# Sixteen late LayerNorm pairs: the statistics moved from VectorE to ScalarE, the scaling fused and moved within the iteration

## The chip, the cores and the metric

One Trainium2 chip; the program runs on 1 core. The metric is the device time of one execution in microseconds (us), as the median of several runs. The kernel before takes 3057.74 us (median of 3 runs, 3051.87 to 3058.26).

## What is computed

The input is 16 sequences of 256 tokens with 128 channels, float32. First an "adaLN" block with a wavelet branch, then four transformer layers. Cut to what matters here:

```python
h = _layernorm(x) * (1 + ca) + sa
x = x + ga * layer_norm(h + wavelet_and_attention(h), gamma, beta)   # the first late norm, k = 0
h = _layernorm(x) * (1 + cb) + sb                                   # the second, k = 1
x = x + gb * ffn(h)
...
def ffn(x):                     # 4 layers, 16 heads of 64, 4 key/value heads, 8 experts, 2 per token
    for l in range(4):
        x = clip(x + attention(rms(x, ln1_w[l])))
        x = clip(x + moe(rms(x, ln2_w[l])))
    return x
```

Both late norms subtract a row's mean over the 128 channels and divide by the root of its variance plus 1e-05. `ca, sa, ga, cb, sb, gb` are per sequence and per channel.

## The kernel before

The tokens of a sequence are two tiles of 128 rows. A prologue (about the first 165 us) does the first norm and the wavelet branch for all sequences. Then one loop runs over 64 iterations, `it = layer * 16 + sequence`, with one more ahead (-1) and one behind. The order of work in an iteration is written out by hand for each of the five engines, with eight numbered places in it, and the engines signal each other through semaphores. Attention runs in groups `q` of four heads, q = 0 to 3: VectorE (DVE) masks scores and takes their maximum (`mask_and_max`), ScalarE (ACT) exponentiates, DVE inverts the sums (`invert`), GpSimd (POOL) multiplies (`normalise`, L1422), TensorE (PE) turns the probabilities (L859) and weighs the values, and after the fourth group projects the heads out (`project_out`, L939). DVE then updates x (`update_x`, L1773, L1776). For the next iteration's queries and keys, DVE multiplies by the cosines and sines (`rope`, L1736, units 0 to 2 after place 3 and units 3 to 4 after place 6), two transfers on SyncE's queue exchange halves (`turn_halves`, L701), and POOL adds the halves (`rope_adds`, L1437).

The mixture of experts runs for eight sequences at a time, in half steps put at the places by a table. From iteration 9 on, nearly every place holds a half step. SyncE (SP) then also issues the tiles' transfers: `begin` for the first two tile sets (in iteration 8 at place 6), `tile_set` at odd places (L651, L653, L663, L675).

**The late norms.** For sequence s and norm k the parts are `norm_statistics` on DVE (L1675 sum, L1676 mean, L1677 subtraction, two L1679 sums of squares), `norm_root` on POOL (L1370, a power of -1/2) and `norm_apply` on DVE (two L1691, one L1694; for k = 0 also L1698, which adds the original x). `norm_apply(s, 0)` counts `x1_ready`, `norm_apply(s, 1)` counts `x_started`. Iteration `it` = -1 to 13 holds the second norm of sequence it+2 and the first norm of sequence it+3. On DVE the statistics of the second norm stand after `invert(it-1, 3)`, its scaling after `invert(it, 0)`; the statistics of the first norm stand after `mask_and_max(it, 1)`, its scaling after `invert(it, 1)`, just ahead of `rope(it+1, units 0 to 2)`. On POOL `norm_root(it+2, 1)` follows `normalise(it-1, 3)`, and `norm_root(it+3, 0)` stands ahead of `normalise(it, 0)`.

**SP's part.** `late_x` is a ring of three sequences. `keep_x1(s)` writes x1 of a sequence out of it, once `x1_ready` allows. `load_late(s)` (two transfers at L525) fills a place of the ring, and waits until the sequence that lay there is out of use:

```python
sp.wait_ge(sem("x_started"), s - LATE_RING + 1)    # what load_late(s) waits for, besides x1_stored
```

SP issues in this order: `keep_x1(it+2)` at the start of the iteration, `turn_halves(it+1, units 0 to 2)` at place 3, `load_late(it+5)` at place 4 (iterations 0 to 10), `tile_set` at odd places, `begin(0)` at place 6 of iteration 8, `turn_halves(it+1, units 3 to 4)` at place 6. A wait on SP holds all that follows on SP.

## Time and profile before

| | |
|---|---|
| median of 3 runs | 3057.74 us (3051.87 to 3058.26) |
| the profiled execution | 3056.16 us |
| its span in the trace | 3053.9 us |
| mean granted TensorE clock, share of full speed | 0.928 |
| DVE busy | 2470.2 us (81%) |
| PE busy | 2578.7 us (84%) |
| ACT busy | 1961.5 us (64%) |
| POOL busy | 1874.9 us (61%) |

The span is the time from the first to the last instruction in the trace; the execution's own time lies 2.3 us above it. Busy shares are averages over the whole span. The late norms run only between 112 and 750 us, so what bounds them is read from the stretches of iterations -1 to 13.

### The profile page before, as it was taken

How to read it: one execution, taken by the hardware profiler on the slowest of the kernel's cores; microseconds unless marked ns; L12 is line 12 of the kernel's file. 1: busy time of each engine (PE TensorE's matmuls, PEld its weight loads, DVE VectorE, ACT ScalarE, POOL GpSimd, SP SyncE). 2: the span in 40 equal slices, each digit the busy share in tenths (PEclk: the TensorE clock that was granted, in tenths of full speed). 3: DMA queues.
4: the chain of work that ended last, by engine and by line, in shares of the span. 5: the costliest groups of instructions: out<-in, count | busy, mean ns of one | idle time of the engine just before them, and what ended most of it. 6: DMA issues, size and time to landing. Idle time of an engine off the chain costs nothing.

```text
span 3053.9 us, 66599 instructions
## 1 busy us (share of the span) xinstructions
PE 2578.7 (84%) x20342; PEld 2057.5 (67%) x20342; DVE 2470.2 (81%) x8431; ACT 1961.5 (64%) x6799; POOL 1874.9 (61%) x1701
## 2 busy tenths in 40 slices
PE   2267878889889998999899989999899988998772
PEld 2255656677677776777677767777677767777661
DVE  8888888788788887888788888888888878887553
ACT  2056666667767776777677766777667766777420
POOL 1146665555676777777676766666666666666334
PEclk7579898999999999999899999999999999999865
DMA  9612222566376645665466625553455524552684
GB/s 353 241 40 87 87 85 94 191 210 218 121 228 199 204 152 168 201 220 183 157 200 210 197 86 196 174 166 120 151 183 185 173 97 152 188 184 89 211 272 120
DMA packets 295870, 518.81 MB, mean 170 GB/s; under 512 B 40736, under 2 KB 166224, under 8 KB 295136
## 3 DMA queue, kind: packets, MB, share of 16 engines
q1 hardware_dynamic: 279136, 480.97, 47.3%
q0 software_dynamic: 16384, 33.59, 3.5%
q8 instruction: 168, 2.75, 0.4%
q14 instruction: 182, 1.49, 0.2%
HBM read 323.79 MB, written 106.73 MB: 141 GB/s over the span
## 4 chain that ended last, share of the span: by engine, by line
PE 45%; DVE 18%; POOL 13%; ACT 8%; DMA 6%; SPq 5%; issue 4%; POOLq 0%; DVEq 0%; ACTq 0%
PE psum L859 9%; PE psum L833 7%; POOL arena L1422 7%; PE psum L939 6%; DMA arena<-arena 5%; PE psum L880 5%; POOL arena L1437 4%; ACT arena L1157 4%; PE psum L989 2%; SPq L625 2%; PE psum L882 2%; DVE arena L1736 2%; PE psum L928 2%; PE psum L999 1%; PE psum L990 1%
## 5 line engine op out<-in xcount | busy, mean ns | idle before, releaser
L1157 ACT ACTIVATE arena<-arena 128x128 f32<-128x128 f32 (+1 forms) x2048 | 902.0, 446 | 27.1 <-DVE arena L1757 27.1
L1422 POOL TENSOR_TENSOR arena<-arena 128x512 f32<-128x512 f32 (+1 forms) x512 | 748.7, 1482 | 198.5 <-DVE arena L1763 188.7
L1166 ACT COPY arena<-psum 128x512 f32<-128x512 f32 x768 | 432.9, 589 | 425.2 <-PE psum L859 423.4
L1437 POOL TENSOR_TENSOR arena<-arena 128x512 f32<-128x512 f32 x320 | 401.9, 1281 | 342.2 <-DMA arena<-arena 342.0
L859 PE MATMUL psum<-arena 128*128 128x128 f32 x3072 | 473.3, 291 | 148.7 <-POOL arena L1422 134.1
L859 PEld LDWEIGHTS psum<-arena 128*128 128x128 f32 x3072 | 360.1, 148 | 252.5 <-POOL arena L1422 173.5
L833 PE MATMUL psum<-arena 64*128 64x128 f32 (+1 forms) x4096 | 479.5, 358 | 59.6 <-DVE arena L1773 28.6
L1757 DVE CUSTOM_DVE_ANT_0 arena<-psum,arena 128x256 f32<-128x256 f32 x1024 | 429.8, 420 | 0.0
L1736 DVE TENSOR_TENSOR arena<-psum,arena 128x512 f32<-128x512 f32 x640 | 399.1, 682 | 37.0 <-PE psum L921 35.4
L1157 ACT ACTIVATION_READ_ACCUMULATOR arena<-arena 128x1 f32 x2048 | 390.6, 191 | 0.0
L833 PEld LDWEIGHTS psum<-arena 64*128 64x128 f32 x4096 | 303.1, 194 | 123.7 <-issue 56.2
L880 PE MATMUL psum<-arena 128*64 128x256 f32 x2048 | 340.5, 412 | 24.4 <-DVE xT_lo L1860 24.2
L1755 DVE CUSTOM_DVE_ANT_0 arena<-psum,arena 128x128 f32<-128x128 f32 x1024 | 292.5, 286 | 33.8 <-PE psum L833 33.3
L1413 POOL DMA_INDIRECT rows_in<-arena x256 | 257.4, 1006 | 79.4 <-issue 68.9
L1767 DVE COPY arena<-psum 128x512 f32<-128x512 f32 x256 | 176.7, 690 | 109.2 <-PE psum L882 108.3
L939 PE MATMUL psum<-arena 128*128 128x128 f32 x2048 | 239.6, 275 | 0.8 <-issue 0.8
L939 PEld LDWEIGHTS psum<-arena 128*128 128x128 f32 x2048 | 233.7, 192 | 3.8 <-issue 3.7
L919 PE MATMUL psum<-h_hi,wqk_hi 128*128 128x256 f32 x640 | 203.5, 318 | 28.2 <-DVE arena L1757 26.8
L1387 POOL DMA_INDIRECT arena<-rows_out,arena x192 | 189.4, 986 | 51.9 <-issue 51.9
L882 PEld LDWEIGHTS psum<-arena 128*64 128x64 f32 x2048 | 150.2, 140 | 79.0 <-issue 5.9
L882 PE MATMUL psum<-arena 128*64 128x128 f32 x2048 | 201.7, 275 | 0.0
L921 PE MATMUL psum<-h_lo,wqk_hi 128*128 128x256 f32 x640 | 184.9, 289 | 0.0
(207 smaller groups left out, 5548.4 us busy)
## 6 DMA issues: line engine op xcount, KB each, us to landing
gu<-gu_kept SPq DMA_DIRECT2D x320, 512.0 KB
wd<-wd_kept SPq DMA_DIRECT2D x320, 256.0 KB
arena<-arena SPq DMA_DIRECT2D x128, 384.0 KB
arena<-arena SPq DMA_DIRECT2D x128, 256.0 KB
arena<-rows_in SPq DMA_DIRECT2D x320, 64.0 KB
rows_out<-arena SPq DMA_DIRECT2D x320, 64.0 KB
rows_in<-arena SPq DMA_DIRECT2D x34, 512.0 KB, 7.8
rows_out<-arena SPq DMA_DIRECT2D x34, 512.0 KB, 13.4
```

Source lines behind the costliest of these rows:

```text
L833: return T.matmul(psum[:, s_bank(("head", it, q, i)), cols], QKT[par][r, 2 + 2 * q + i // 2, rows * P:(rows + 1) * P], QKT[par][r, q // 2, ...
L859: mm = T.transpose(psum[:, t_bank(key), j * P:(j + 1) * P], probs[:, q, head, tile * P:(tile + 1) * P], ident)
L880: return T.matmul(psum[r, bank, c0:c0 + S], v[:, 0, kv], pt[:, 0:S], start=True, stop=False, skip_group_check=True)
L882: return T.matmul(psum[r, bank, c0 + P:c0 + S], v[:, 1, kv], pt[:, S:S + P], start=False, stop=True, skip_group_check=True)
L939: mm = T.matmul(psum[:, s_bank(("out", it)), t * P:(t + 1) * P], oT[:, c, t * P:(t + 1) * P], wo[:, c, :], start=(c == 0), stop=(c == NH / ...
L1157: ins = A.activation(a, a, ACT.Exp, bias=negmax[:, q, k:k + 1], scale=-1.0, accum_out=rowsum[:, q, k:k + 1])
L1166: A.copy(turned[:, 4 * P * i:4 * P * (i + 1)], psum[:, t_bank(key), :]).then_inc(sem("t_free"), 1)
L1422: ins = G.tensor_tensor(a, a, r[:, :, t:t + 1].broadcast_to([P, 4, P * (t + 1)]), ALU.mult)
L1437: G.tensor_tensor(keys_and_queries(it, u), keys_and_queries(it, u), turned_part[:, u, :], ALU.add) \
L1736: return V.tensor_tensor(dst.rearrange("p (i s) -> p i s", i=2), psum[:, s_bank(("qk", it, u)), :].rearrange("p (i s) -> p i s", i=2), tab ...
L1755: V.tensor_tensor_reduce(probs[:, q, i, 0:P], psum[:, s_bank(key), 0:P], mask[:, P:2 * P], -SCALE, 3.0e38, ALU.add, ALU.min, negmax[:, q, ...
L1757: V.tensor_tensor_reduce(probs[:, q, i, P:3 * P], psum[:, s_bank(key), P:3 * P], mask, -SCALE, 3.0e38, ALU.add, ALU.min, negmax[:, q, 2 * ...
```

## The change

- The statistics are taken on ACT: two activations sum x times -1/128 into `norm_mean` (the negative mean), two more sum the squares of x plus that into `norm_var`. On ACT `norm_statistics(it+2, 1)` stands between `copy_probs(it, 0)` and `copy_logits(it-1)`, and `norm_statistics(it+3, 0)` between `copy_probs(it, 1)` and `copy_ranks(it-1)`. The three of the prologue follow the eight copies there.
- `norm_root` on POOL becomes two instructions (variance times 1/128 plus 1e-05, then the power). Both of an iteration now follow `normalise(it, 2)`.
- `norm_apply` on DVE becomes four fused operations: twice (x + negative mean) times coefficient, twice that times the root plus the other coefficient; for k = 0 the addition of the original x remains. The first norm, now of sequence it+2, is scaled after `invert(it, 0)`; the second, of sequence it+2 as well, at the end of the iteration, after place 7.
- `keep_x1(it+2)` on SP moves to place 4, ahead of `load_late(it+5)`.

```diff
--- before.py
+++ after.py
@@ -709,8 +709,6 @@
             load_late(LATE_RING + 1)
             for it in range(NIT):
                 l, s = it // B, it % B
-                if it + 2 < B:
-                    keep_x1(it + 2)
                 if it - 1 in PIECES:
                     store_piece(it - 1)
                 if it in PIECES:
@@ -734,6 +732,8 @@
                         begin(it // HB)
                     if p == 3 and it + 1 < NIT:
                         turn_halves(it + 1, range(N_QK1))
+                    if p == 4 and it + 2 < B:
+                        keep_x1(it + 2)
                     if p == 4 and it + 2 + LATE_RING < B:
                         load_late(it + 2 + LATE_RING)
                     if p == 6 and it == HB:
@@ -1141,6 +1141,31 @@
                 A.copy(x[:, ST * b:ST * b + ST, :].rearrange("p a b -> p (a b)"),
                        psum[:, [0, 1, 6, 7][b % 4], 0:S]).then_inc(sem("yt_copied"), 1)
 
+            def norm_statistics(s, k):
+
+                src = late_x[:, s % LATE_RING] if k else x[:, seq_tiles(s), :]
+                if k:
+                    act.wait_ge(sem("x1_ready"), s + 1)
+                    at_least(act, "x_started", s)
+                else:
+                    at_least(act, "x1_ready", s)
+                    if s < LATE:
+                        act.wait_ge(sem("yt_copied"), s + 1)
+                    else:
+                        t_was_read(act, ("late", (s - LATE) // 2))
+                for t in range(ST):
+                    ins = A.activation(norm_junk[:, k, t, :], src[:, t, :], ACT.Identity, scale=-1.0 / C,
+                                       accum_out=norm_mean[:, k, t:t + 1])
+                ins.then_inc(sem("norm_mean"), 1)
+                act.wait_ge(sem("norm_mean"), 2 * s + k + 1)
+                for t in range(ST):
+                    ins = A.activation(norm_junk[:, k, t, :], src[:, t, :], ACT.Square, bias=norm_mean[:, k, t:t + 1],
+                                       accum_out=norm_var[:, k, t:t + 1])
+                ins.then_inc(sem("norm_var"), 1)
+
+            for s, k in ((0, 0), (0, 1), (1, 0)):
+                norm_statistics(s, k)
+
             def copy_late(k):
 
                 t_is_full(act, ("late", k))
@@ -1319,6 +1344,8 @@
                 place_end(it, 4)
                 if now:
                     copy_probs(it, 0)
+                if it + 2 < B:
+                    norm_statistics(it + 2, 1)
                 if old:
                     copy_logits(it - 1)
                 place(it, 5)
@@ -1331,6 +1358,8 @@
                     share_out(it - 1)
                 if now:
                     copy_probs(it, 1)
+                if it + 3 < B:
+                    norm_statistics(it + 3, 0)
                 if old:
                     copy_ranks(it - 1)
                 if now:
@@ -1367,7 +1396,10 @@
             def norm_root(s, k):
 
                 pool.wait_ge(sem("norm_var"), 2 * s + k + 1)
-                G.tensor_tensor(norm_rstd[:, k, :], norm_var[:, k, :], minus_half[:, 0:ST], ALU.pow) \
+                G.tensor_scalar(norm_rstd[:, k, :], norm_var[:, k, :], 1.0 / C, EPS, ALU.mult, ALU.add) \
+                    .then_inc(sem("norm_safe"), 1)
+                pool.wait_ge(sem("norm_safe"), 2 * s + k + 1)
+                G.tensor_tensor(norm_rstd[:, k, :], norm_rstd[:, k, :], minus_half[:, 0:ST], ALU.pow) \
                     .then_inc(sem("norm_root"), 1)
 
             norm_root(0, 0)
@@ -1441,14 +1473,10 @@
                 now, coming, old = 0 <= it < NIT, it + 1 < NIT, it >= 1
                 if old:
                     normalise(it - 1, 3)
-                if it + 2 < B:
-                    norm_root(it + 2, 1)
                 if it >= 2:
                     scatter(it - 2)
                 if coming:
                     root(it + 1)
-                if now and it + 3 < B:
-                    norm_root(it + 3, 0)
                 if now:
                     normalise(it, 0)
                 if old:
@@ -1460,10 +1488,12 @@
                     gather(it + 2)
                 if coming:
                     rope_adds(it + 1, range(N_QK1))
-                if it == -1:
+                if now:
+                    normalise(it, 2)
+                if it + 2 < B:
+                    norm_root(it + 2, 1)
+                if it + 3 < B:
                     norm_root(it + 3, 0)
-                if now:
-                    normalise(it, 2)
                 if B <= it + 2 < NIT and (it + 2) % HB == 0:
                     gather(it + 2)
                 if coming:
@@ -1664,22 +1694,6 @@
             synthesise(low1[0], 0, syn[0], S // 2, syn[0])
             V.memset(done_flags[:, 3:4], 0.0).then_inc(sem("syn_ready"), 1)
 
-            def norm_statistics(s, k):
-
-                xs = x[:, seq_tiles(s), :]
-                src = late_x[:, s % LATE_RING] if k else xs
-                if k == 0 and s < LATE:
-                    dve.wait_ge(sem("yt_copied"), s + 1)
-                if k == 0 and s >= LATE:
-                    t_was_read(dve, ("late", (s - LATE) // 2))
-                step(V.tensor_reduce(norm_mean[:, k, :], src, AX, ALU.add))
-                step(V.tensor_scalar(norm_mean[:, k, :], norm_mean[:, k, :], 1.0 / C, None, ALU.mult))
-                step(V.tensor_tensor(xs, src, per_row(norm_mean[:, k, :]), ALU.subtract))
-                for t in range(ST):
-                    ins = V.tensor_tensor_reduce(norm_junk[:, k, t, :], xs[:, t, :], xs[:, t, :], 1.0 / C, EPS,
-                                                 ALU.mult, ALU.add, norm_var[:, k, t:t + 1])
-                ins.then_inc(sem("norm_var"), 1)
-
             def norm_apply(s, k):
 
                 xs = x[:, seq_tiles(s), :]
@@ -1687,11 +1701,14 @@
                 if k == 0:
                     dve.wait_ge(sem(f"late_in{s % LATE_RING}"), 32 * (s // LATE_RING + 1))
                 dve.wait_ge(sem("norm_root"), 2 * s + k + 1)
+                src = late_x[:, s % LATE_RING] if k else xs
                 for t in range(ST):
-                    ins = V.scalar_tensor_tensor(xs[:, t, :], xs[:, t, :], norm_rstd[:, k, t:t + 1], coeff[:, 2 * k, :],
-                                                 ALU.mult, ALU.mult)
+                    ins = V.scalar_tensor_tensor(xs[:, t, :], src[:, t, :], norm_mean[:, k, t:t + 1], coeff[:, 2 * k, :],
+                                                 ALU.add, ALU.mult)
                 step(ins)
-                ins = V.tensor_tensor(xs, xs, coeff[:, 2 * k + 1:2 * k + 2, :].broadcast_to([P, ST, C]), ALU.add)
+                for t in range(ST):
+                    ins = V.scalar_tensor_tensor(xs[:, t, :], xs[:, t, :], norm_rstd[:, k, t:t + 1],
+                                                 coeff[:, 2 * k + 1, :], ALU.mult, ALU.add)
                 if k == 0:
                     step(ins)
                     xr = late_x[:, s % LATE_RING]
@@ -1701,7 +1718,6 @@
                     ins.then_inc(sem("x_started"), 1)
 
             for s, k in ((0, 0), (0, 1), (1, 0)):
-                norm_statistics(s, k)
                 norm_apply(s, k)
 
             def second_half(it):
@@ -1897,21 +1913,17 @@
                 if old:
                     copy_o(it - 1, 2)
                     invert(it - 1, 3)
-                if it + 2 < B:
-                    norm_statistics(it + 2, 1)
                 if coming and it + 1 >= B:
                     combine(it + 1)
                 place(it, 1)
                 if now:
                     mask_and_max(it, 1)
-                if now and it + 3 < B:
-                    norm_statistics(it + 3, 0)
                 if old:
                     copy_o(it - 1, 3)
                 if now:
                     invert(it, 0)
-                if it + 2 < B:
-                    norm_apply(it + 2, 1)
+                if now and it + 2 < B:
+                    norm_apply(it + 2, 0)
                 if now:
                     second_half(it)
                 if now and it % HB == HB - 1:
@@ -1926,8 +1938,6 @@
                 if now:
                     mask_and_max(it, 2)
                     invert(it, 1)
-                if now and it + 3 < B:
-                    norm_apply(it + 3, 0)
                 place(it, 3)
                 if coming:
                     rope(it + 1, range(N_QK1))
@@ -1948,9 +1958,9 @@
                 if old:
                     route(it - 1)
                 place(it, 7)
+                if it + 2 < B:
+                    norm_apply(it + 2, 1)
                 if it == -1:
-                    norm_statistics(it + 3, 0)
-                    norm_apply(it + 3, 0)
                     second_half(it)
 
             def finish(s):
```

How the rows stand on two queues shows what stands behind which wait. First SyncE, iteration 0, from the first exchange to the second. L701 is `turn_halves` (64x1536 for units 0 to 2, 64x1024 for units 3 to 4), `x_kept` is `keep_x1`, and `norm_kept` and `in_L_attn_x` are the two transfers of `load_late(5)`. Before:

```order
L701 DMA arena<-arena 64x1536 [waits s_free]
L701 DMA arena<-arena 64x1536
L525 DMA arena<-norm_kept 128x512 [waits x_started,x1_stored]
L525 DMA arena<-in_L_attn_x 128x2x128
L701 DMA arena<-arena 64x1024 [waits s_free]
L701 DMA arena<-arena 64x1024
L525 DMA x_kept<-arena 128x256 [waits x1_ready]
```

and with the change:

```order
L701 DMA arena<-arena 64x1536 [waits s_free]
L701 DMA arena<-arena 64x1536
L525 DMA x_kept<-arena 128x256 [waits x1_ready]
L525 DMA arena<-norm_kept 128x512 [waits x_started,x1_stored]
L525 DMA arena<-in_L_attn_x 128x2x128
L701 DMA arena<-arena 64x1024 [waits s_free]
L701 DMA arena<-arena 64x1024
```

`keep_x1` now stands ahead of `load_late` in the same iteration; the wait for `x_started` stood ahead of the second exchange before and does so still, but what counts `x_started` now stands at the end of DVE's iteration.

Then POOL, iteration 1, from the adds of units 0 to 2 on. Before (L1437 is `rope_adds`, L1422 `normalise`, L1370 `norm_root`):

```order
L1437 TENSOR_TENSOR arena<-arena 128x512 [waits turned_in0]
L1437 TENSOR_TENSOR arena<-arena 128x512 x2
L1422 TENSOR_TENSOR arena<-arena 128x4x128 [waits rinv_ready]
L1422 TENSOR_TENSOR arena<-arena 128x4x256
L1437 TENSOR_TENSOR arena<-arena 128x512 [waits turned_in3]
L1437 TENSOR_TENSOR arena<-arena 128x512
L1422 TENSOR_TENSOR arena<-arena 128x4x128 [waits rinv_ready]
L1422 TENSOR_TENSOR arena<-arena 128x4x256
L1370 TENSOR_TENSOR arena<-arena 128x2 [waits norm_var]
```

and with the change, whose lines have other numbers (L1469 `rope_adds`, L1454 `normalise`, L1399 and L1402 `norm_root`):

```order
L1469 TENSOR_TENSOR arena<-arena 128x512 [waits turned_in0]
L1469 TENSOR_TENSOR arena<-arena 128x512 x2
L1454 TENSOR_TENSOR arena<-arena 128x4x128 [waits rinv_ready]
L1454 TENSOR_TENSOR arena<-arena 128x4x256
L1399 TENSOR_SCALAR arena<-arena 128x2 [waits norm_var]
L1402 TENSOR_TENSOR arena<-arena 128x2 [waits norm_safe]
L1399 TENSOR_SCALAR arena<-arena 128x2 [waits norm_var]
L1402 TENSOR_TENSOR arena<-arena 128x2 [waits norm_safe]
L1469 TENSOR_TENSOR arena<-arena 128x512 [waits turned_in3]
L1469 TENSOR_TENSOR arena<-arena 128x512
```

Four small instructions now stand between `normalise(it, 2)` and the second `rope_adds`, with `normalise(it, 3)` behind that.

Last DVE with the change, iteration 2, from `invert(2, 0)` (L1779) on: L1706, L1710 and L1715 are the scaling of the first norm of sequence 4, L1789 and L1792 `update_x(1)`:

```order
L1779 RECIPROCAL arena<-arena 128x8 [waits exp_done]
L1706 SCALAR_TENSOR_TENSOR arena<-arena 128x128 [waits norm_root,late_in1]
L1706 SCALAR_TENSOR_TENSOR arena<-arena 128x128
L1710 SCALAR_TENSOR_TENSOR arena<-arena 128x128 [waits dve_step]
L1710 SCALAR_TENSOR_TENSOR arena<-arena 128x128
L1715 TENSOR_TENSOR arena<-arena 128x256 [waits dve_step]
L1789 TENSOR_TENSOR arena<-arena,psum 128x256 [waits s_full,x1_ready]
L1792 TENSOR_SCALAR arena<-arena 128x256 [waits s_free]
```

Two scalings and one addition stood there before (L1691 twice, L1694), for the second norm; now there are four fused operations and the addition, for the first.

## Rows read from the trace of the kernel before

**Rows 1.** Engines' busy time, share of the span, instructions, whole execution

```profile
PE 2578.7 (84%) x20342; PEld 2057.5 (67%) x20342; DVE 2470.2 (81%) x8431; ACT 1961.5 (64%) x6799; POOL 1874.9 (61%) x1701
```

**Rows 2.** Stretches, iterations 3 and 11: length, busy PE PEld DVE ACT POOL, clock, DMA, GB/s

```profile
287.20:329.00 41.80, 33.23 (x259) 25.53 (x259) 36.10 (x126) 26.52 (x98) 27.02 (x25) 0.92 0.23 80
643.40:692.00 48.60, 43.02 (x353) 34.95 (x352) 40.64 (x142) 33.15 (x114) 27.41 (x25) 1.00 0.65 213
```

**Rows 3.** Chain that ended last, iteration 3: start, duration, what

```profile
304.16 1.28 DVE arena L1691 x2
...
307.50 1.94 DVE arena L1698
```

**Rows 4.** The same chain in iteration 2

```profile
264.07 0.49 DVE arena L1691 x2
...
265.04 1.16 DVE arena L1698
...
268.15 0.47 issue
```

**Rows 5.** POOL in order of time, iterations 2, 3 and 8: start, duration, line

```profile
277.72 2.90 POOL L1422 TENSOR_TENSOR arena<-arena 128x512 f32<-128x512 f32 x2
...
298.44 2.89 POOL L1422 TENSOR_TENSOR arena<-arena 128x512 f32<-128x512 f32 x2
...
320.78 2.89 POOL L1422 TENSOR_TENSOR arena<-arena 128x512 f32<-128x512 f32 x2
324.42 2.50 POOL L1437 TENSOR_TENSOR arena<-arena 128x512 f32<-128x512 f32 x2 [0.75 <-DMA arena<-arena]
328.95 2.90 POOL L1422 TENSOR_TENSOR arena<-arena 128x512 f32<-128x512 f32 x2 [2.04 <-DVE arena L1763]
...
528.88 2.89 POOL L1422 TENSOR_TENSOR arena<-arena 128x512 f32<-128x512 f32 x2
```

**Rows 6.** SP's queue in order of time, iteration 3

```profile
314.38 0.53 SPq L525 DMA_DIRECT2D arena<-norm_kept  x1
314.96 0.76 SPq L525 DMA_DIRECT2D arena<-in_L_attn_x  x1
321.45 1.11 SPq L701 DMA_DIRECT2D arena<-arena  x2
```

**Rows 7.** POOL's groups by form, 112 to 750 us: busy, mean ns, idle before

```profile
L1370 POOL TENSOR_TENSOR arena<-arena 128x2 f32<-128x2 f32 x32 | 22.3, 698 | 125.1 <-DVE arena L1679 125.1
...
L1393 POOL TENSOR_SCALAR arena<-arena 128x2 f32<-128x2 f32 x14 | 3.7, 268 | 3.8 <-ACT arena L1180 3.6
```

**Rows 8.** DVE in order of time, iteration 3, ahead of update_x

```profile
299.40 0.42 DVE L1773 TENSOR_TENSOR arena<-arena,psum 128x256 f32<-128x256 f32 x1 [2.58 <-PE psum L939]
```

**Rows 9.** ACT in order of time, iteration 3, an activation that accumulates

```profile
293.18 0.31 ACT L1180 ACTIVATE arena<-arena 128x128 f32<-128x128 f32 x1
```

**Rows 10.** Chain that ended last, iteration 12: the statistics

```profile
691.88 0.29 DVE arena L1675
...
695.17 0.51 DVE arena L1679 x4
```

**Rows 11.** SP's queue in order of time, iterations 8 and 9

```profile
523.07 0.76 SPq L525 DMA_DIRECT2D arena<-in_L_attn_x  x1
...
532.97 1.11 SPq L701 DMA_DIRECT2D arena<-arena  x2
...
576.51 0.35 SPq L651 DMA_DIRECT2D arena<-rows_in  x1
...
581.97 1.40 SPq L675 DMA_DIRECT2D rows_out<-arena  x2
```

**Rows 12.** DVE, then POOL in order of time, end of iteration 9

```profile
588.18 0.69 DVE L1867 TENSOR_TENSOR arena<-arena,psum 128x512 f32<-128x512 f32 x1
...
594.88 2.90 POOL L1422 TENSOR_TENSOR arena<-arena 128x512 f32<-128x512 f32 x2 [4.43 <-DVE arena L1763]
```

**Rows 13.** DVE in order of time, prologue

```profile
144.61 2.56 DVE L1691 SCALAR_TENSOR_TENSOR arena<-arena 128x128 f32<-128x128 f32 x2 [4.33 <-POOL arena L1370]
```

More of the change, by code:

```diff
@@ L1462, in _ @@
                     rope_adds(it + 1, range(N_QK1))
-                if it == -1:
-                    norm_root(it + 3, 0)
                 if now:
                     normalise(it, 2)
+                if it + 2 < B:
+                    norm_root(it + 2, 1)
+                if it + 3 < B:
+                    norm_root(it + 3, 0)
                 if B <= it + 2 < NIT and (it + 2) % HB == 0:
```

## The prediction, made before the changed kernel was run

> **What bounds the kernel now.** I began with the busy times [rows 1]: PE 84%, DVE 81%, ACT 64%. Averages over the whole span don't say what the late norms cost, since those run only up to 750 us. So I read the stretches from one `normalise(it, 3)` to the next [rows 2]. Iteration 3 takes 41.8 us with PE busy for 33.2 and DVE for 36.1: neither is full, a chain through several engines sets the length. Iteration 11, with expert work at nearly every place, takes 48.6 us with PE busy for 43.0.
>
> Then the chain that ended last. In the light iterations it runs from `normalise(it-1, 3)` through `project_out`, `update_x`, `rope`, the exchange of halves, `rope_adds` and `normalise(it, 2)` back to `normalise(it, 3)`. The scaling of the first norm lies on it, just ahead of `rope`: in iteration 3 from 304.16 to 309.44, 5.3 us, its operations slow because POOL runs beside them (two L1691 in 1.28, one addition in 1.94) [rows 3]; in iteration 2 from 264.07 to 266.20, 2.1 us (0.49 for the two) [rows 4]. Last come the queues: what SP and POOL do between `normalise(it, 2)` and `normalise(it, 3)` [rows 5, 6], since the change moves a signal that SP waits for.
>
> The second half of an iteration, from `normalise(it, 2)` to `normalise(it, 3)`, now takes 328.95 - 320.78 = 8.2 us in iteration 3, and 287.20 - 277.72 = 9.5 in iteration 2 [rows 2, 5]: the ends of the seven, and I take 9.1 for their mean. `rope_adds` ends at 326.92, 2.04 us ahead of `normalise(3, 3)`, which waits for the inversion [rows 5]. That 2.04 is all the slack there is behind SP's second exchange.
>
> **The change, part by part.** Sums are made against the profiled execution, 3056.16 us; it lies 1.6 us below the median, inside the spread of the runs, and I add nothing for that. About 0.2% (6 us) is what a measurement of this kernel can tell from no change.
>
> *Statistics to ACT.* Five DVE instructions per norm go, four accumulating activations come. One takes 0.31 [rows 9], so a norm costs ACT 1.2 to 1.5 us. They stand ahead of copies for which ACT waits on PE anyway, at 64% busy [rows 1]: 0, at most 1 per iteration if that cover fails. The DVE time saved is off the chain in light iterations, where DVE waits for PE at 299.40 [rows 8].
>
> *Scaling of the first norm to behind `invert(it, 0)`.* Two pairs and an addition now stand where a pair and an addition stood. DVE had 2.58 us idle there before `update_x` [rows 8], POOL's next `normalise` begins only at 298.44 [rows 5], so the second pair's 0.5 is covered: 0. At POOL-contended prices the group costs 1.28 + 1.28 + 1.94 = 4.5 [rows 3], against some 1.0 now: 3.5 - 2.58 = 0.9 on the path, the upper bound. The Trainium skill ("SBUF — State Buffer", Who interferes with whom) has it that a DVE instruction with two SBUF inputs and a POOL instruction that reads SBUF lock each other out for a whole instruction. The slow pairs of rows 3 agree with that in direction. By it, since `invert(it, 0)` is also what releases POOL's `normalise(it, 0)`, the group would always collide, some 0.9 us more in each of 14 iterations, 13 us in all; I take 0 because rows 5 and 8 show POOL still at other work there.
>
> *What leaves the chain ahead of `rope`.* 5.3 us in iterations 1, 3 and 7, 2.1 in the others. But `rope`'s last unit waits for PE: in iteration 2 there is a wait of 0.47 before it already at 268.15, so it starts at 268.63 with the scaling or without [rows 4]. Bounds 0 and 2.1, I take 0.8, nearer to the waiting row. By the same distance from the inversion (4.6 us) the unit could start at 308.7 in iteration 3, where it now starts 2.4 us behind the scaling, as in iteration 2, at 311.9: the gain lies between 3.2 and 5.3, I take 4.4. Mean over iterations 1 to 7: (3 x 4.4 + 4 x 0.8) / 7 = 2.3.
>
> *The wait that is put in their place.* At place 4 SP stands in `load_late(it+5)` until `x_started` counts sequence it+2. That count now comes from `norm_apply(it+2, 1)` at the end of DVE's iteration, and its root from POOL behind `normalise(it, 2)`. Behind it on SP stands `turn_halves(it+1, units 3 to 4)`; for that transfer POOL's second `rope_adds` waits, and `normalise(it, 3)` stands behind `rope_adds` on POOL; PE's last group and `project_out` wait for that. From the start of `normalise(it, 2)`: 2.9 [rows 5]; the root's two instructions 0.27 + 0.70 and a signal, 1.0 [rows 7]; two pairs on DVE 1.1 [rows 4]; a signal 0.1; `load_late`'s two issues 314.38 to 315.72, 1.3 [rows 6]; from the exchange's issue to the adds 324.42 - 321.45 = 3.0, and the adds 2.5 [rows 5, 6]. That is 11.9; up to one more where DVE is late with `route` or contended; I take 12.5 for the 9.1 of now: +3.4. The longer idle of PE at the boundary also keeps its granted clock low for longer (0.92 in iteration 3, 1.00 in the full iteration 11 [rows 2]): 0 to 2, I take 0.8.
>
> **The sum.**
> - Prologue and iterations -1 and 0: the wait of 4.33 for the root and half of the 2.1 by which that pair was slow go [rows 4, 13]: -5 (-8 to 0).
> - Iterations 1 to 7: 7 x (3.4 + 0.8 - 2.3) = +13 (+3 to +25).
> - Iteration 8: `begin(0)` starts on SP at 523.83 now, 5.1 us ahead of `normalise(8, 2)` at 528.88 [rows 5, 11]. Then it starts behind `x_started`: 528.88 - 4.4 (gained ahead of it) + 2.9 + 1.0 + 1.1 + 0.1 + 1.3 = 530.9, 7 us later, and with it the exchange behind it, now issued at 532.97: +7 (+3 to +10).
> - Iterations 9 and 10: the tile set of place 5 (576.51 to 583.37, 6.9 us [rows 11]) is also held. DVE ends its place 7 at 588.87, and `normalise(9, 3)` starts 6.0 later [rows 12]. With the change there follow 1.1 + 0.1 + 1.3 + 6.9 + 3.0 + 2.5 = 14.9: +8.9, less some 1 gained ahead, so +8 each, +16 (+8 to +20).
> - Iterations 11 and 12 have no `load_late`. There the statistics (691.88 to 695.68, 3.8 us) lie on the chain [rows 10], and the scaling of 2.1 too; half of these 5.9 is gained, the other half meets PE, which is busy for 43.0 of 48.6 [rows 2]: -3 each, -6 (-10 to -2).
> - Iterations from 13 on: nothing changes, 0.
>
> -5 + 13 + 7 + 16 - 6 = +25: **3081 us**; the forecast's own range 3058 to 3106.
>
> **The rivals.**
> *SP's wait is covered, and the kernel is faster.* If `x_started` arrives so early that the second `rope_adds` ends before the inversion that `normalise(it, 3)` waits for, SP costs nothing. From `x_started` to the end of the adds are 1.3 + 3.0 + 2.5 and a signal, 7 us, so it decides at 7 us before that inversion. Then -5, 3 x -4.4 and 4 x -0.8 (-16), iteration 8 -4, iterations 9 and 10 -1 each, iterations 11 and 12 -6: -33, with half of the 0.8 terms lost again 3025. For it speaks that DVE is loaded at 81% [rows 1] and loses 2 to 5 us of chain per iteration. Against it: `normalise(it, 2)` alone starts only 8.2 to 9.5 ahead, and POOL's 2.9 must pass first. The Trainium skill ("Perfetto Trace Analysis", Identifying the Most-Contended Engine, and Optimizing Scalar/DVE Operations) would side with this rival: work on the engine of highest occupancy first, and offload a saturated DVE to Scalar. DVE at 81% beside ACT at 64% is such a case by its averages. Chance 0.2.
>
> *Gain and loss cancel.* If the late exchange costs iterations 1 to 7 only what the chain gave back (0), if tiles fetched earlier cover half of what iterations 8 to 10 lose (+12), and -5 and -6 stand: 3057. For it speaks the tile ring, which holds work of more than one set. Chance 0.13.
>
> *The statistics on ACT hold PE up.* ACT's 1.5 us twice an iteration land ahead of the copies PE waits for; at 1 us in each of 14 iterations +14 on the sum, 3095. Against it the idle time of ACT at both places. It lies in the upper range and has no chance of its own.
>
> **How the numbers follow.** Forecast 0.67, faster rival 0.2, cancelling 0.13. The predicted time is the forecast's. The range reaches up to its upper end, 3106, and down over the cancelling case into the faster one, to 3035: about 0.58 of the forecast, all of the cancelling case and near half of the faster one lie inside. Faster by over 0.2%: 0.2; within: 0.13; slower: 0.67.
>
> **What would show it.** Right, step by step: SP shows `load_late` starting after DVE's last scaling, with the second `turn_halves` right behind; the second half of iterations 1 to 7 takes 12 to 13 us; iterations 9 and 10 take some 56 us, iterations 11 and 12 some 45.5; ACT's statistics lie in its former idle time. Wrong: if the second `rope_adds` still ends ahead of the inversion, or if iterations 1 to 7 come out below 41 us in the mean, the faster rival has it; if PE waits for ACT's copies, the third.

## The result: 3099.39 us, 1.4% slower

The changed kernel takes 3099.39 us (median of 4 runs, 3094.61 to 3105.05); the kernel before, run beside it, 3054.80 (4 runs). The ratio is 1.014, with a 95% interval of 1.0114 to 1.0165. The profiled execution took 3102.41 us, span 3100.6, which is 46.7 more than the span before.

Where it came from, read at the start of `normalise(it, 3)` on POOL in both traces (us, the change against the kernel before):

| stretch | forecast | measured |
|---|---|---|
| up to `normalise(0, 3)` (199.27 before, 195.09 after) | -5 | -4.2 |
| iterations 1 to 7 (296.3 before, 317.2 after) | +13 | +20.9 |
| iteration 8 (45.2, 54.3) | +7 | +9.0 |
| iterations 9 and 10 (102.6, 121.6) | +16 | +18.9 |
| iterations 11 and 12 (97.1, 93.5) | -6 | -3.5 |
| from iteration 13 to the end | 0 | +5.6 |
| sum | +25 | +46.7 |

The busy times of the profile after, the line that answers to [rows 1]:

```profile
PE 2581.3 (83%) x20342; PEld 2063.5 (67%) x20342; DVE 2383.0 (77%) x8239; ACT 2007.9 (65%) x7055; POOL 1877.3 (61%) x1733
```

VectorE lost 87 us of work and ScalarE gained 46: the change does what it says, and the kernel is 45 us slower. The stretches of iterations 3 and 11, columns as in [rows 2]:

```profile
286.79:330.56 43.77, 32.02 (x259) 24.73 (x259) 27.93 (x113) 29.38 (x113) 27.20 (x28) 0.89 0.21 73
688.10:734.84 46.74, 42.77 (x352) 35.01 (x351) 37.32 (x129) 35.91 (x130) 27.44 (x27) 1.00 0.73 244
```

In iteration 3 DVE is busy for 27.9 us where it was 36.1, and the stretch is 2.0 us longer.

**The wait on SP.** SP's queue in order of time, iteration 3 of the changed kernel, from `keep_x1` to the second exchange; it answers to [rows 6]:

```profile
311.54 0.58 SPq L525 DMA_DIRECT2D x_kept<-arena  x1
322.94 0.33 SPq L525 DMA_DIRECT2D arena<-norm_kept  x1
323.32 0.44 SPq L525 DMA_DIRECT2D arena<-in_L_attn_x  x1
323.80 1.12 SPq L701 DMA_DIRECT2D arena<-arena  x2
```

SP issues `keep_x1` at 311.54 and then nothing for 10.8 us. `load_late` goes out at 322.94, and the second exchange behind it at 323.80. What SP waits for is the last scaling on DVE (DVE in order of time):

```profile
321.61 0.61 DVE L1706 SCALAR_TENSOR_TENSOR arena<-arena 128x128 f32<-128x128 f32 x2
322.25 0.61 DVE L1710 SCALAR_TENSOR_TENSOR arena<-arena 128x128 f32<-128x128 f32 x2
```

It ends at 322.86, 0.08 us before SP goes on. POOL in the same stretch, answering to [rows 5]:

```profile
317.71 2.91 POOL L1454 TENSOR_TENSOR arena<-arena 128x512 f32<-128x512 f32 x2
...
320.86 0.71 POOL L1402 TENSOR_TENSOR arena<-arena 128x2 f32<-128x2 f32 x1
...
321.83 0.70 POOL L1402 TENSOR_TENSOR arena<-arena 128x2 f32<-128x2 f32 x1
328.12 2.49 POOL L1469 TENSOR_TENSOR arena<-arena 128x512 f32<-128x512 f32 x2 [5.59 <-DMA arena<-arena]
330.56 1.05 POOL L1454 TENSOR_TENSOR arena<-arena 128x512 f32<-128x512 f32 x1
```

POOL finishes the roots at 322.53 and stands idle for 5.59 us, released by the transfer. `normalise(3, 3)` follows the adds at 330.56 with no gap: it no longer waits for the inversion, which is done at 325.8. From `normalise(it, 2)` to `normalise(it, 3)` iterations 1 to 7 take 13.2 us in the mean, for 9.1 before.

In iteration 9 the tile set of place 5 stands behind the same wait (SP in order of time):

```profile
599.48 0.59 SPq L525 DMA_DIRECT2D x_kept<-arena  x1
616.39 0.34 SPq L525 DMA_DIRECT2D arena<-norm_kept  x1
...
623.17 1.40 SPq L675 DMA_DIRECT2D rows_out<-arena  x2
624.62 1.12 SPq L701 DMA_DIRECT2D arena<-arena  x2
```

The scaling there ends at 616.31; then follow `load_late`, the tile set and the exchange, 17.3 us behind `normalise(9, 2)` (607.32). The held tiles are missed too. One line of PE (L978, which turns the rows of an expert tile), then POOL:

```profile
623.21 0.69 PE L978 MATMUL psum<-arena 128*128 128x128 f32 x2 [8.50 <-DMA arena<-rows_in]
```

```profile
627.70 2.51 POOL L1469 TENSOR_TENSOR arena<-arena 128x512 f32<-128x512 f32 x2 [15.32 <-DMA arena<-arena]
631.78 2.91 POOL L1454 TENSOR_TENSOR arena<-arena 128x512 f32<-128x512 f32 x2 [1.58 <-DVE arena L1779]
```

PE stands idle for 8.50 us until the rows of the held tile have landed. `normalise(9, 3)` starts 1.6 us behind the adds: here it waits for the inversion, which the idle PE made late. PE has such a wait in iterations 8 (11.5 us) and 10 (8.7 us) as well; the kernel before has none there.

**A second place.** PE and DVE ahead of `update_x(2)`, answering to [rows 8]; first `project_out` on PE, then DVE in order of time:

```profile
296.94 3.76 PE L939 MATMUL psum<-arena 128*128 128x128 f32 x32
```

```profile
297.46 1.36 DVE L1706 SCALAR_TENSOR_TENSOR arena<-arena 128x128 f32<-128x128 f32 x2
298.86 2.13 DVE L1710 SCALAR_TENSOR_TENSOR arena<-arena 128x128 f32<-128x128 f32 x2
301.03 0.42 DVE L1715 TENSOR_TENSOR arena<-arena 128x256 f32<-128x256 f32 x1
301.49 0.42 DVE L1789 TENSOR_TENSOR arena<-arena,psum 128x256 f32<-128x256 f32 x1
```

The pairs take 1.36 and 2.13 us here and 0.61 each at the end of the iteration: POOL's `normalise(3, 0)` runs beside them from 297.63 to 300.59. `project_out` ends at 300.70, and `update_x` (L1789) starts 0.79 later, the moment the scaling is done. Before, it started 0.04 behind `project_out`, with 2.58 us of idle DVE ahead of it [rows 8].

### The profile page after: what moved, and what is told of

The parts are those of the page before. It is cut to its first block, busy times and chain, and to the rows that moved or that the text cites. A ratio compares the mean times of both kernels' runs of the same rounds, so it can differ in the third digit from the quotient of the medians.

```text
span 3100.6 us, 66732 instructions
## 1 busy us (share of the span) xinstructions
PE 2581.3 (83%) x20342; PEld 2063.5 (67%) x20342; DVE 2383.0 (77%) x8239; ACT 2007.9 (65%) x7055; POOL 1877.3 (61%) x1733
## 4 chain that ended last, share of the span: by engine, by line
PE 43%; DVE 15%; POOL 14%; ACT 10%; DMA 8%; SPq 5%; issue 4%; POOLq 0%; DVEq 0%; ACTq 0%
PE psum L859 9%; POOL arena L1454 7%; PE psum L833 6%; DMA arena<-arena 6%; ACT arena L1182 5%; PE psum L939 5%; POOL arena L1469 5%; PE psum L880 4%; SPq L625 2%; PE psum L989 2%; PE psum L882 2%; PE psum L919 2%; PE psum L928 1%; DVE arena L1752 1%; PE psum L921 1%
## 5 line engine op out<-in xcount | busy, mean ns | idle before, releaser
L1454 POOL TENSOR_TENSOR arena<-arena 128x512 f32<-128x512 f32 (+1 forms) x512 | 746.9, 1479 | 165.6 <-DVE arena L1779 160.9
L1469 POOL TENSOR_TENSOR arena<-arena 128x512 f32<-128x512 f32 x320 | 402.4, 1284 | 408.7 <-DMA arena<-arena 408.4
L1752 DVE TENSOR_TENSOR arena<-psum,arena 128x512 f32<-128x512 f32 x640 | 399.4, 681 | 51.8 <-PE psum L921 50.8
```

Source lines behind the costliest of these rows:

```text
L1454: ins = G.tensor_tensor(a, a, r[:, :, t:t + 1].broadcast_to([P, 4, P * (t + 1)]), ALU.mult)
L1469: G.tensor_tensor(keys_and_queries(it, u), keys_and_queries(it, u), turned_part[:, u, :], ALU.add) \
L1752: return V.tensor_tensor(dst.rearrange("p (i s) -> p i s", i=2), psum[:, s_bank(("qk", it, u)), :].rearrange("p (i s) -> p i s", i=2), tab ...
```

## The experiments

Ratios are to the kernel before, run in turn on the same chip; its median lay between 3048 and 3059 us in these sets of runs, so ratios are compared and not times. "Second half" is `normalise(it, 2)` to `normalise(it, 3)`.

**1. The wait taken off SP's path.** `load_late` moves to the next iteration, where its condition has long been met.

```diff
+                    if p == 2 and it >= 1 and it + 1 + LATE_RING < B:
+                        load_late(it + 1 + LATE_RING)
                     if p == 3 and it + 1 < NIT:
                         turn_halves(it + 1, range(N_QK1))
...
-                    if p == 4 and it + 2 + LATE_RING < B:
-                        load_late(it + 2 + LATE_RING)
```

> The changed kernel, with load_late(it+5) moved from place 4 of its iteration to place 2 of the next one, ahead of the first exchange; nothing else differs, and its wait for x_started is then met long before. Theory SP (the wait for x_started holds the second exchange behind it): the issue of the second exchange goes back from 6.1 us behind normalise(it, 2) to about 0, the second half of iterations 1 to 7 from 13.2 to some 9 to 10, iteration 8 gives back 9 and iterations 9 and 10 their 19: 3099 - 25 - 9 - 19 = about 3045, and with the clock's share (1.4 us in each of seven) 3036; 3030 to 3055, faster than the kernel before. Rival theory (the moved work itself costs: statistics on ACT ahead of PE's copies, two more fused operations behind invert(it, 0), two roots between normalise(it, 2) and the adds): over 3085.

Measured: 0.9916 (0.9885 to 0.9947), 3032.21 us. One edit to SP's order turns 1.4% slower into 0.8% faster. SP in order of time, iteration 3:

```profile
297.15 1.11 SPq L701 DMA_DIRECT2D arena<-arena  x2
298.31 0.59 SPq L525 DMA_DIRECT2D x_kept<-arena  x1
304.63 1.10 SPq L701 DMA_DIRECT2D arena<-arena  x2
```

and POOL:

```profile
304.48 2.90 POOL L1454 TENSOR_TENSOR arena<-arena 128x512 f32<-128x512 f32 x2
...
309.26 2.57 POOL L1469 TENSOR_TENSOR arena<-arena 128x512 f32<-128x512 f32 x2
313.70 2.90 POOL L1454 TENSOR_TENSOR arena<-arena 128x512 f32<-128x512 f32 x2 [1.86 <-DVE arena L1779]
```

The exchange goes out 0.15 us behind `normalise(3, 2)`, the adds end 1.9 us before `normalise(3, 3)`, which again waits for the inversion. PE's waits for `rows_in` in iterations 8 to 10 shrink to 1.3 us in all. The rival, that the moved work itself costs, would have stayed above 3085.

**2. The late count alone, in the kernel before.** `norm_apply(it+2, 1)` goes to the end of DVE's iteration; all else stays.

```diff
                 if now:
                     invert(it, 0)
-                if it + 2 < B:
-                    norm_apply(it + 2, 1)
...
                 place(it, 7)
+                if it + 2 < B:
+                    norm_apply(it + 2, 1)
```

> The kernel before, with one edit: norm_apply(it+2, 1) stands at the end of DVE's iteration and no longer behind invert(it, 0), so x_started counts late; statistics, roots, the other scaling and SP stay. Theory SP: the loss is this late count alone, so iterations 1 to 7 lose 3 to 5 us each, iteration 8 about 9, 9 and 10 some 19 together: 3055 + 28 + 28 = 3111, 3090 to 3125. Rival theory (the moved work itself): 3050 to 3062.

Measured: 1.0214 (1.0185 to 1.0242), 3124.32 us, at the upper end of what the first theory allowed. The late signal alone makes the kernel before slower than the whole change does; `turn_halves` goes out 5.6 to 6.0 us behind `normalise(it, 2)` in iterations 1 to 7, and 14.3 and 16.4 in 8 and 9.

**3. The late count, with `load_late` out of the way.** Experiment 2 with the edit of experiment 1.

> The kernel before with both edits: norm_apply(it+2, 1) at the end of DVE's iteration, and load_late at place 2 of the next iteration. Theory SP: what the late count costs by itself goes again, 3045 to 3060, since only the place on SP makes it cost. If the late scaling costs in another way (it stands ahead of the next iteration's mask_and_max on DVE), it stays 10 or more above the kernel before.

Measured: 0.9994 (0.9967 to 1.0021). The late scaling costs nothing by itself that the time shows. With 1 and 2 this settles what makes the kernel slower: SP's order, with `x_started` late.

**4. The scaling of the first norm moved, statistics left on VectorE.** Experiment 3, with one more edit.

```diff
                     invert(it, 0)
+                if now and it + 3 < B:
+                    norm_apply(it + 3, 0)
...
                     invert(it, 1)
-                if now and it + 3 < B:
-                    norm_apply(it + 3, 0)
```

> The kernel before with three edits: the two of the run before this one (late scaling of the second norm, load_late in the next iteration) and the scaling of the first norm, norm_apply(it+3, 0), moved from ahead of rope to behind invert(it, 0). The statistics stay on VectorE, in the old form. It divides the 26 us by which the changed kernel beat the kernel before once SP's wait was gone. If leaving the chain ahead of rope is what gains (my term: 2.3 us in each of iterations 1 to 7, 4 in iteration 8, 1 each in 9 and 10): 3030 to 3042. If the statistics' leaving VectorE is what gains: 3050 to 3062, as without the third edit.

Measured: 1.0013 (0.9993 to 1.0033), the second outcome by its number. The trace shows that it doesn't divide the two as meant. DVE in order of time, iteration 3:

```profile
292.39 0.20 DVE L1763 RECIPROCAL arena<-arena 128x8 f32<-128x8 f32 x1 [0.65 <-ACT arena L1157]
293.80 2.97 DVE L1691 SCALAR_TENSOR_TENSOR arena<-arena 128x128 f32<-128x128 f32 x2 [1.21 <-POOL arena L1370]
...
297.72 0.42 DVE L1773 TENSOR_TENSOR arena<-arena,psum 128x256 f32<-128x256 f32 x1
```

The root comes late from POOL, the scaling waits 1.21 us for it and then collides with `normalise` (2.97 for a pair), and `update_x` starts late. From `update_x` to the first exchange iterations 2 to 7 became about 1.8 us shorter than in experiment 3, and as much was lost ahead of `update_x`. Inconclusive; experiment 9 asks again.

**5. `load_late` at place 6.** In the kernel before, to see why the exchange took 4.3 to 4.9 us.

```diff
-                    if p == 4 and it + 2 + LATE_RING < B:
+                    if p == 6 and it + 2 + LATE_RING < B:
                         load_late(it + 2 + LATE_RING)
```

> The kernel before with load_late moved from place 4 to place 6, right ahead of the second exchange (and of begin(0) in iteration 8); x_started counts early as before, so SP doesn't wait. It measures the exchange that in the changed kernel took 4.3 to 4.9 us from issue to the adds, where it took 3.0 to 3.9 before. If load_late's own transfers, issued right ahead, slow it: 4.3 to 4.9 in iterations 1 to 7, and the time hardly moves, 3052 to 3066, as 2 us of slack cover most of it. If it was something else of the late issue: 3.0 to 3.9.

Measured: 1.0003 (0.9981 to 1.0025), 3.0 to 4.2 us from issue to the adds (3.0 in iterations 1, 3 and 5, where POOL stood ready for them). The test missed its aim: SP reached place 6 early and issued `load_late` some 6 us ahead of the exchange. Experiment 7 repeats it properly.

**6. The second norm's scaling one place further.** Experiment 1, with `norm_apply(it+2, 1)` moved from the end of the iteration to behind `invert(it, 3)` in the next.

```diff
                     invert(it - 1, 3)
+                if old and it + 1 < B:
+                    norm_apply(it + 1, 1)
...
-                if it + 2 < B:
-                    norm_apply(it + 2, 1)
+                if it == -1:
+                    norm_apply(1, 1)
```

> The changed kernel with load_late in the next iteration (as in the first experiment), and the second norm's scaling moved on from the end of the iteration to behind invert(it-1, 3) of the next, so that it no longer stands ahead of mask_and_max(it, 0) and of that inversion. If DVE's order sets normalise(it, 3), the second half of iterations 1 to 7 shortens by up to 1.2 us each: 3022 to 3030. If the chain through PE and ACT sets it, no change from the first experiment, 3032; if the next iteration's first work waits for the scaling, slower, 3035 to 3045.

Measured: 0.9898 (0.9872 to 0.9924), 3023.03 us. Iterations 1 to 7 become some 0.6 us shorter each than in experiment 1 in the two profiles, as in the first outcome; the two intervals overlap, so the times don't show it.

**7. The transfers right ahead of the exchange.** In the kernel before, the `load_late` of the iteration before between SP's wait for the second exchange and that exchange; the call at place 4 goes.

```diff
                 s_was_read(sp, ("qk", it, units[-1]))
+                if units[0] == N_QK1 and 1 <= it < B - 1 - LATE_RING:
+                    load_late(it + 1 + LATE_RING)
```

> The kernel before, with load_late issued right between SP's wait for the second exchange and that exchange, so that its two transfers go out 1.3 us or less ahead of it, as in the changed kernel, but with no wait for x_started. In the run with load_late at place 6 SP issued it some 6 us ahead of the exchange, so that run didn't test this. If load_late's transfers slow the exchange: 4.3 to 4.9 us from issue to the adds in iterations 1 to 7, POOL waiting for the transfer. If not: about 3.0, and the 4.3 to 4.9 of the changed kernel comes from elsewhere. The time: 3055 to 3070, as 2 us of slack cover a later exchange of 1.3 to 3.

Measured: 1.0009 (0.9975 to 1.0043), and from issue to adds 4.56 to 4.90 us in iterations 1 to 7. SP, then POOL, iteration 3:

```profile
319.81 0.43 SPq L525 DMA_DIRECT2D arena<-in_L_attn_x  x1
320.29 1.12 SPq L703 DMA_DIRECT2D arena<-arena  x2
```

```profile
324.93 2.50 POOL L1437 TENSOR_TENSOR arena<-arena 128x512 f32<-128x512 f32 x2 [3.65 <-DMA arena<-arena]
```

So `load_late`'s transfers, issued just ahead, make the exchange 1.6 us slower, with SP held by `x_started` or not.

**8. More work on ScalarE.** Experiment 1 with eight small activations more ahead of each norm's statistics.

```diff
+                for i in range(8):
+                    A.activation(spare[:, i, :], src[:, 0, 16 * i:16 * i + 16], ACT.Identity)
                 for t in range(ST):
```

> The changed kernel with load_late in the next iteration (the first experiment, 3032), and eight small activations more, some 1.5 us, ahead of each norm's statistics on ACT: the suspected cost there doubled; they write to spare memory. My term: ACT's idle time hides the statistics, 0 to 1 us per iteration; doubled, 0 to 10 over the 15 iterations, 3030 to 3044. If the statistics hold PE up through ACT's copies: 2 to 3 us per iteration, 3060 to 3075.

Measured: 0.9953 (0.9931 to 0.9975), 3041.12 us, inside the first outcome. The eight take 0.95 us in the trace, beside 1.6 for the statistics, so the added work grew by three fifths and was not doubled. `update_x` is 2.7 us later than in experiment 1 at iteration 0, no later than that at 10, and 4.9 at 13: the light iterations hide it, 11 to 13 show about 1.1 us each. A further 8 us come after iteration 13, where the two kernels do the same; that part is not explained.

**9. The first norm's scaling back ahead of `rope`.** Experiment 1 with that part of the change undone; the statistics stay on ACT.

```diff
-                if now and it + 2 < B:
-                    norm_apply(it + 2, 0)
...
                     invert(it, 1)
+                if now and it + 2 < B:
+                    norm_apply(it + 2, 0)
```

> The changed kernel with load_late in the next iteration (the first experiment, 0.9916 of the kernel before), with one part of the change undone: the first norm's scaling goes back to behind invert(it, 1), ahead of rope; the statistics stay on ACT. If leaving that place is what gains (my term: 2.3 us in each of iterations 1 to 7, 4 in iteration 8, 1 each in 9 and 10, some 22 in all): about 22 above the first experiment, 0.997 to 1.001. If the statistics' move alone gains: no change, 0.990 to 0.994.

Measured: 1.0021 (0.9990 to 1.0053), against 0.9916, a little above the first outcome. All of the gain hangs on the place of that scaling; the statistics' move to ACT by itself gives nothing that can be measured. What it may contribute is indirect: the root is ready an iteration early, which experiment 4 lacked; no run tests that by itself. DVE in order of time, iteration 3:

```profile
297.70 0.57 DVE L1706 SCALAR_TENSOR_TENSOR arena<-arena 128x128 f32<-128x128 f32 x2
298.30 1.44 DVE L1710 SCALAR_TENSOR_TENSOR arena<-arena 128x128 f32<-128x128 f32 x2
299.77 2.00 DVE L1715 TENSOR_TENSOR arena<-arena 128x256 f32<-128x256 f32 x1
301.81 3.68 DVE L1752 TENSOR_TENSOR arena<-psum,arena 128x512 f32<-128x512 f32 x6
```

4.1 us of scaling stand ahead of `rope` (L1752), and here its six groups then run without a wait for PE.

**10. `begin(0)` behind the exchange.** Experiment 6 with one move in iteration 8.

```diff
-                    if p == 6 and it == HB:
-                        begin(0)
                     if p == 6 and it + 1 < NIT:
                         turn_halves(it + 1, range(N_QK1, N_QK))
+                    if p == 6 and it == HB:
+                        begin(0)
```

> The fastest so far (the second norm's scaling in the next iteration, load_late in the next iteration, 0.9898), with begin(0) in iteration 8 issued behind the second exchange. There normalise(8, 3) waited for rope_adds, which ended 3.7 us behind the inversion, and the exchange went out 3.8 us behind normalise(8, 2) since begin(0) held SP. If the mechanism of the prediction (SP's order holds the exchange) is right: iteration 8 shortens by 3 to 4 us, 3019 to 3021 or 0.988 to 0.990 of the kernel before, which the times alone can hardly tell; the trace can. If the tiles come too late for it: iteration 9 gives it back.

Measured: 0.9880 (0.9832 to 0.9928). The exchange goes out 0.6 us ahead of `normalise(8, 2)` and no longer 3.8 behind. But `normalise(8, 3)` gains nothing: the inversion ahead of it now comes 14.3 us behind `normalise(8, 2)`, where it came 7.9 behind, so the wait has moved. PE names what delays the inversion, the tiles that now go out behind the exchange:

```profile
510.22 0.69 PE L978 MATMUL psum<-arena 128*128 128x128 f32 x2 [6.04 <-DMA arena<-rows_in]
```

Experiment 6 has no such wait. The second half of iteration 8 takes 14.6 us for 11.6 there, and iteration 9 is 2.4 us shorter; the ratio can't be told from that of experiment 6.

**11. The first norm's scaling behind `update_x`.** Experiment 6 with the scaling moved past `update_x` and `low_h`.

```diff
-                if now and it + 2 < B:
-                    norm_apply(it + 2, 0)
...
                     low_h(it + 1)
+                if now and it + 2 < B:
+                    norm_apply(it + 2, 0)
```

> The kernel of the sixth experiment (load_late and the second norm's scaling in the next iteration, 0.9898 of the kernel before), with the first norm's scaling behind update_x and low_h instead of behind invert(it, 0). In the trace of the changed kernel that scaling takes 4 us beside POOL's normalise, and update_x starts 0.5 to 1.3 us behind the end of project_out, where before it started 0.04 behind. If the scaling behind invert(it, 0) is what makes update_x late: it starts 0.04 behind project_out again, and the scaling, now beside POOL's roots and waits, is 1.5 to 2.5 us long. If that new place is covered (rope waits for PE): 0.4 to 1 us less per iteration, 10 us in all, 0.985 to 0.988. If it then holds mask_and_max(it, 2) and rope back instead: the same or slower, 0.990 to 0.996, with the gain of update_x lost again before the first exchange.

Measured: 0.9923 (0.9903 to 0.9944), the third outcome. `update_x(1)` to `(5)` start 0.04 us behind `project_out` again, and the scaling takes 1.7 us instead of 4. But from `update_x` to the first exchange it takes 11 us in iterations 3 to 6 for 8.8 to 9.5 in experiment 6: what was gained ahead is lost behind. The ratio lies above that of experiment 6, but the intervals overlap.

## Why the prediction came out as it did

The direction, the place and the mechanism were right: `x_started` counted late, SP stopped in `load_late`, and the second exchange, `rope_adds` and `normalise(it, 3)` came late behind it. Experiments 1 to 3 show it from three sides. The last link was another one in iteration 9, and one step was wrong throughout. The loss was 45 us and not 25, so several terms of the sum were too small. For iterations 1 to 7, per iteration:

| term | forecast | measured |
|---|---|---|
| second half | +3.4 | +4.1 |
| of it, `normalise(it, 2)` to the exchange's issue | 6.4 | 6.1 |
| of it, issue to adds | 3.0 | 4.6 |
| PE slower up to `project_out` | +0.8 | +0.4 |
| `update_x` behind `project_out` | 0 | +0.9 |
| `update_x` to `normalise(it, 2)` | -2.3 | -2.4 |
| sum | +1.9 | +3.0 |

The forecast's second half held 0.6 us of reserve beside its terms, which the longer exchange used up.

**The step that failed: "the second pair's 0.5 is covered: 0".** The scaling behind `invert(it, 0)` is on the path. I argued from POOL, which began the next `normalise` only at 298.44, 2.8 us behind the inversion [rows 5]. In the changed kernel POOL's root is gone from there and POOL waits for the inversion itself: `normalise(3, 0)` starts 0.17 us behind the scaling's first instruction. `update_x(1)` to `(5)` and `(7)` then start 0.5 to 1.3 us behind `project_out` (mean 0.9), `(9)` and `(10)` 1.3. At 0.61 us a pair the scaling would have ended some 1.5 us ahead of `project_out` in iteration 3. The Trainium skill ("SBUF — State Buffer", Who interferes with whom) says that DVE instructions with two SBUF inputs and POOL's reads exclude each other, and the prediction worked out 0.9 us per iteration from it and set it aside. The trace agrees with that rule, 0.61 us for a pair alone and 1.36 to 2.13 beside POOL. Experiment 11 took the collision away: the pairs took 0.61 us each beside an idle POOL and `update_x` started on time again, but the one other place that was tried gave the gain back.

**A term mis-sized: the exchange, 3.0 us.** That row was read where `load_late`'s transfers had gone out 6.5 us earlier [rows 6]. Held by the wait, they go out right ahead of the exchange, and it takes 4.6. Experiment 7 shows the same with no wait at all.

**The clock** went the way that was forecast, at half the size. From `normalise(it-1, 3)` to `update_x(it-1)`, first the kernel before, columns as in [rows 2]:

```profile
245.90:260.20 14.30, 11.26 (x74) 9.00 (x74) 9.47 (x36) 7.37 (x28) 12.08 (x12) 0.76 0.06 19
287.10:299.40 12.30, 8.99 (x74) 7.27 (x74) 9.17 (x36) 8.18 (x32) 10.12 (x11) 1.00 0.07 23
```

then the changed kernel:

```profile
243.10:258.10 15.00, 12.05 (x84) 9.58 (x84) 6.09 (x15) 7.98 (x30) 10.88 (x11) 0.76 0.06 20
286.80:301.50 14.70, 11.75 (x82) 9.45 (x83) 5.95 (x16) 7.47 (x28) 10.76 (x11) 0.73 0.06 20
```

Before, two of seven such stretches ran at the full clock (1.00, the 2.4 GHz level); after, all lie at 0.71 to 0.79, part of each at the 1.2 GHz level, behind a stretch in which PE waited for POOL (6.45 us at the end of iteration 4). In the kernel before, the end of `project_out` comes 12.2 us behind `normalise(it-1, 3)` in the two stretches at 1.00 and 14.2 to 14.4 in the three at 0.76. In the mean over iterations 1 to 7 the changed kernel loses 0.4 us per iteration up to there.

**Iteration 8** (+9.0 for +7): the second half grew by 11.3 us, as the sum had it (7 + 4.4). Of the 4.4 that should have been gained ahead of it, 2.3 were: `update_x` started 0.9 behind `project_out`, and PE reached the end of `project_out` 1.6 later. **Iterations 9 and 10** (+18.9 for +16) took 65.2 and 56.3 us; the prediction's "some 56" for both doesn't agree with its own sum, 8 on top of 54.1 and 48.5. Iteration 9 lost 11.2 and not 8, and its last wait is one that the sum didn't have: not the exchange and the adds, but PE without the rows of the held tile, and the inversion late behind it. **The start** came out near the forecast (-4.2 for -5) by luck: iteration 0 has the wait on SP too (13.5 us from `normalise(0, 2)` to `normalise(0, 3)` for 9.7), which the sum left out, and what stands ahead of `normalise(0, 2)` gained 8.0. **Iterations 11 and 12** gave 3.5 back and not 6. The chain of waits of the changed kernel at the end of iteration 11 names what took the place of VectorE's statistics:

```profile
723.20 0.70 ACT arena L1157 x4
723.92 0.88 ACT arena L1162 x4
...
728.63 1.56 DVE arena L1706 x2
730.21 0.61 DVE arena L1710 x2
```

ACT's statistics (L1157, L1162) and the scaling are both on it there. My 0 for ACT held in the light iterations and not in these (experiment 8). After iteration 13 the two kernels do the same, and the changed one still loses 4.6 us in steps of both signs; I have no cause for that.

**The faster rival** came near once its condition was made true: experiment 1 gains 0.84%, some 26 us, for the 31 that it added up. Term by term part of that is luck: in the profile the stretch up to `normalise(0, 3)` gained 9.3 us for its 5, iterations 1 to 7 gained 7.9 for its 16. The Trainium skill's advice named beside it ("Perfetto Trace Analysis", Optimizing Scalar/DVE Operations), to offload a saturated VectorE to ScalarE, is not what gained: with the statistics offloaded and the scaling in its old place the kernel is at 1.0021 (experiment 9). **The cancelling rival** fell with iterations 8 to 10, where no prefetched tile covered the wait: PE stood 11.5, 8.5 and 8.7 us for the rows. **The third**, ACT holding PE up, is bounded by experiment 8: 0.95 us more per norm made the kernel some 11 us slower than experiment 1 by the ratios, and their intervals overlap.

## What to carry to other kernels

When an edit moves the instruction that gives a signal, list who waits for that signal and what stands behind each waiter on its in-order queue: here a load that nobody needed for two iterations held back an exchange, and later tiles, that POOL and PE needed at once. Put a wait for a late signal behind the urgent transfers of its queue, or into the next iteration; that one move was worth 2.2%. And read a duration from a row only with its neighbours: the exchange and the scaling were each priced from rows whose neighbours the change then moved.

## What the runs showed of the hardware

- `load_late`'s two transfers, issued right ahead on the same queue, lengthened the exchange from 3.0 to 4.6 us, issue to use, whether SP had waited (changed kernel) or not (experiment 7); issued some 6 us ahead they left it at 3.0 in the iterations where POOL stood ready (experiment 5).
- A pair of 128x128 scalings on VectorE takes 0.61 us alone, and 1.36, 2.13 or 2.97 beside POOL's `normalise`, by where it falls.
- The kernel before had medians from 3048 to 3059 us in different sets of runs, on different chips; some of the variants differ by less, so only ratios of runs made in turn are compared.
